# Two extra matmuls ahead of each bank of attention scores

**Profiler page.** The page is one execution under the profiler, slowest core; times in us unless marked ns, Lnnn a source line. Parts: engine busy times, 40 slices in busy tenths (PEclk is TensorE's granted clock), DMA queues, the critical chain, the costliest instruction groups (busy, mean ns, idle before and its releaser), DMA issues.

```text
span 447.4 us, 10831 instructions
## 1 busy us (share of the span) xinstructions
PE 361.4 (81%) x3197; PEld 279.3 (62%) x3198; DVE 315.2 (70%) x702; ACT 198.6 (44%) x390; POOL 205.1 (46%) x243
## 2 busy tenths in 40 slices
PE   0478778787767972655899999999999999999980
PEld 0456556566656751654777777777777777677750
DVE  1899999899999867971986666666666666566650
ACT  1688677776867842012732222222222234233420
POOL 0564554544554430335235555555555444643431
PEclk9975556555565555555999999999999999999995
DMA  7425454454445420022013322222322322313211
GB/s 229 151 104 170 142 155 162 157 208 150 155 152 152 171 91 12 0 94 72 26 16 53 53 47 47 47 47 47 52 53 47 48 38 37 48 37 44 35 20 23
DMA packets 28365, 37.92 MB, mean 85 GB/s; under 512 B 3152, under 2 KB 24784, under 8 KB 28208
## 3 DMA queue, kind: packets, MB, share of 16 engines
q1 hardware_dynamic: 20848, 27.32, 18.8%
q0 software_dynamic: 7488, 10.23, 14.4%
HBM read 28.10 MB, written 9.44 MB: 84 GB/s over the span
## 4 chain that ended last, share of the span: by engine, by line
PE 54%; DVE 25%; issue 7%; POOL 5%; DMA 4%; ACT 2%; DVEq 1%; POOLq 1%; SPq 1%; ACTq 0%
PE bank L1068 23%; PE bank L1093 22%; DVE weights L692 4%; DVE x2n L703 4%; DVE kq L673 3%; PE bank L1039 3%; POOL rstd L459 2%; PE bank L1053 2%; DMA seq_in<-normed_rows,gather_now 2%; DVE x2split L709 2%; DMA b1c<-b_in 1%; DVE seq_in L680 1%; DVE rotary L663 1%; DVE rotary L660 1%; DVE rotary L650 1%
## 5 line engine op out<-in xcount | busy, mean ns | idle before, releaser
L609 ACT ACTIVATE raw<-bank,b1c 128x256 f32<-128x256 f32 (+1 forms) x192 | 72.9, 430 | 142.0 <-PE bank L1068 141.5
L1068 PE MATMUL bank<-rotary,weights 128*128 128x256 bf16 (+1 forms) x1152 | 116.2, 256 | 2.8 <-DVE rotary L873 2.1
L1068 PEld LDWEIGHTS bank<-rotary,weights 128*128 x1152 | 99.4, 98 | 19.9 <-issue 4.4
L530 POOL DMA_INDIRECT out_rows<-context,scatter_now x39 | 63.1, 1618 | 83.3 <-DVE context L913 73.8
L945 PE MATMUL bank<-cstb,kq 128*128 128x128 bf16 x256 | 31.5, 301 | 40.0 <-DVE kq L673 25.5
L465 POOL TENSOR_SCALAR_AFFINE_SELECT masked<-masked 128x512 f32<-128x512 f32 x48 | 43.3, 931 | 38.3 <-ACT masked L556 38.2
L492 POOL DMA_INDIRECT seq_in<-normed_rows,gather_now x39 | 46.3, 1186 | 26.6 <-POOL gather_now L484 20.9
L903 DVE TENSOR_TENSOR context<-bank,raw 128x256 f32<-128x256 f32 x39 | 15.2, 421 | 61.1 <-PE bank L1093 61.1
L1093 PE MATMUL bank<-weights,kq 128*128 x320 | 54.0, 326 | 0.0
L945 PEld LDWEIGHTS bank<-cstb,kq 128*128 128x128 bf16 x256 | 25.8, 138 | 44.0 <-issue 42.4
L1093 PE MATMUL bank<-weights,masked 128*128 x304 | 51.4, 326 | 0.0
(11 more groups left out here) (123 smaller groups left out, 527.1 us busy)
## 6 DMA issues: line engine op xcount, KB each, us to landing
weights<-w_in SPq DMA_DIRECT2D x16, 1024.0 KB, 5.5
seq_in<-x_in SPq DMA_DIRECT2D x16, 128.0 KB, 2.1
context<-ctx_in SPq DMA_DIRECT2D x16, 128.0 KB, 2.1
out_rows<-seq_in SPq DMA_DIRECT2D x16, 128.0 KB, 1.7
normed_rows<-x2split SPq DMA_DIRECT2D x16, 128.0 KB, 1.7
raw<-b_in_ SPq DMA_DIRECT2D x1, 1024.0 KB, 4.7
cst<-const_in_ SPq DMA_DIRECT2D x1, 716.5 KB, 5.4
seq_in<-normed_rows,gather_now POOLq DMA_INDIRECT x39, 3.2
```

The costliest lines, as they stand in the source:

```text
L530: pool.indirect_dma_start(out=out, out_offset=bass.IndirectOffsetOnAxis(ap=scatter_now[tile[2]][:, half:half + 1], axis=0), in_=yout[side] ...
L609: last = nc.scalar.activation(act32[:, c * ROWS:c * ROWS + n], h_ps[pair][:, c % 2 * ROWS:c % 2 * ROWS + n], ACT.Gelu, bias=b1c[:, bass.ds ...
L1068: last = nc.tensor.matmul(h_ps[c // 2][:, c % 2 * ROWS:c % 2 * ROWS + rows], weights[:, bass.ds(e * (8 * CHUNK) + d * 2 * CHUNK + c // 2 * ...
```

**Old kernel.**

| | us |
|---|---|
| median of 3 runs | 446.0 (445.82 to 447.37) |
| the profiled execution | 449.1, its span 447.4 |
| TensorE busy | 361.4 (81%) |
| VectorE busy | 315.2 (70%) |
| ScalarE busy | 198.6 (44%) |
| GpSimd busy | 205.1 (46%) |

**Reference program.**

```python
x = x + jnp.tanh(g_xattn[0]) * _L0_xattn_ref(_layernorm(x, axis=-1), ctx_1024, ctx_1024)
x = x + jnp.tanh(g_ffn[0]) * _L0_ffn_ref(_layernorm(x, axis=-1), L0_ffn_router_w, L0_ffn_w1, L0_ffn_b1, L0_ffn_w2, L0_ffn_b2)

# _L0_xattn_ref: q, k rotated by position, D the causal decay of each head
scores = jnp.einsum('bhsd,bhtd->bhst', q, k) * D[None]
out = jnp.einsum('bhst,bhtd->bhsd', scores, v)

# _L0_ffn_ref
probs = jax.nn.softmax(jnp.einsum('bsd,de->bse', x, router_w), axis=-1)
weights, idx = jax.lax.top_k(probs, TOP_K)      # then normalised: dispatch
h = jax.nn.gelu(jnp.einsum('bsd,edh->besh', x, w1) + b1[None, :, None, :], approximate=False)
out_e = jnp.einsum('besh,ehd->besd', h, w2) + b2[None, :, None, :]
out = jnp.einsum('besd,bse->bsd', out_e, dispatch)
```

**Patch.** Ahead of the four score matmuls of each bank, and behind the wait that frees the bank, TensorE issues two matmuls of the bf16 identity (128 x 128) with four blocks of kT as the moving operand, 512 columns each, into the same bank. The scores then overwrite the bank (`start=True`). No wait and no signal is added or moved. It makes 8 matmuls a sequence, 128 in the kernel.

```diff
+BUSY = 2
...
         def scores(i, n, which):
...
                         if j == 0:
                             pe.wait_ge(outT_ok, t)
                         else:
                             pe.wait_ge(copied, 3 * t + j - 3)
+                    for _ in range(BUSY):
+                        nc.tensor.matmul(sc_ps[j][:, :], identity_b, kT[:, 0:4, :], start=True, stop=True)
                     for g in range(4):
                         at = j // 2 * 4 + g
                         last = nc.tensor.matmul(sc_ps[j][:, g * P:(g + 1) * P], kT[rows, at, :], qT[rows, at, :],
                                                 start=True, stop=True)
                     last.then_inc(score_made, 1)
```

**Estimate beforehand.** The prediction took VectorE to pace the attention stage, with slack in TensorE. From 446.0 us it added 1.5 us for the middle and took off 3 us at the end, giving 444.5 us, between 440 and 452.

**After the run.** Run time went up by 1.7%.

| | before | after |
|---|---|---|
| median | 446.7 us (445.8 to 447.5, 4 runs) | 455.4 us (451.6 to 458.8, 4 runs) |
| the profiled execution, its span | 449.1, 447.4 | 454.2, 452.4 |

The changed kernel is slower: ratio 1.0171, 95% interval 1.0106 to 1.0236. The ratio leaves out the execution of 458.8 us, as it is over 1.5% above the fastest of the same kernel; the other three took 451.6, 454.2 and 456.7 us, and their median is 7.5 us above that of before.

What follows compares the result with a forecast made beforehand.

Steps and rivals of the forecast that it cites:

- no change as the likeliest case: Whole kernel: time within 0.5% of before, chance 0.37, against faster 0.36 and slower 0.27.
- 0.43 us at 1.2 GHz: Each filler matmul of 512 columns: estimated from eight transposes taking 1.01 us; half of it at 2.4 GHz.
- the long step as 10.0 us: Middle of the attention stage: a step for one sequence takes 8.8 or 10.0 us, mean 9.4 us.
- Neither needs TensorE: Middle of the attention stage: VectorE's work and the rstd from GpSimd, the chain's leading lines, do not depend on TensorE.
- A full TensorE does not stay slow: Attention stage: after 4.00 of 4.00 us busy at 68 to 72 us, the clock stood at 0.89 next.
- the 0.1 us a step: Middle of the attention stage: little delay per step from the fillers, +1.5 us in all.
- The mean clock: Attention stage: TensorE's clock goes up and down, around 0.75 on average.
- strongest way to the slower side: Clock at 1.2 GHz for most of the stage, fourteen steps and the tail grow; with half of that, 459 us.
- price of 1.7 us a step: Attention loop: growth of each of fourteen steps if the clock stays at 1.2 GHz, less where it rises.
- The gain of 3 us at the end: End of the stage, 152 to 164.5 us: 3.7 us less at 2.4 GHz, 3.4 more at 1.2; taken as -3 us.
- halved 10.9 us of TensorE's chain: End of the stage: TensorE's 10.9 us at 1.2 GHz become about 5.5 at 2.4 GHz, plus 1.7 of fillers.

**Why the prediction was wrong.**

The forecast was 444.5 us (440 to 452), no change as the likeliest case; it measured 455.4 us (454.2 by the three executions that the ratio of 1.0171 uses). **The main cause of the loss** is that the fillers' time at 1.2 GHz reaches the chain in two places. One is the fill of the pipeline, where no engine has other work (fillers in the first two sequences alone: 450.0 us against 446.5, ratio 1.0088). The other is those steps of the middle in which the clock stays low for 10 to 12 us, so that VectorE, by the traces, has to wait for TensorE's outputs (fillers in sequences 2 to 13 alone: 449.0 us, 1.0062). With the last two sequences' fillers (1.0027, an interval that just includes no change) the parts add up to 1.77%, and the whole change measured 1.71%.

1. **The fill was left out of the sum.** It is one of the two largest errors, with the end of the stage (6). The forecast priced a step of the middle and the end, and took the first sequences for steps like the others. There TensorE's eight fillers and sixteen score matmuls stood alone on the chain: 6.00 us from the first filler to the next transposes, 1.75 us from the scores to the same point before. The fill (from TensorE's first matmul to VectorE's first x2n, the normalised input of the second layer) grew by 4.06 us, from 17.92 to 21.98, in the changed kernel and in the one with fillers in the first two sequences alone. TensorE started at 1.2 GHz, since eight transposes took 1.01 us there, and 0.61 later. The Trainium skill, page "TensorE: Matmul & The Clock Gate", part 1, says that throttled is the default state and activity lifts it, and this trace agrees: the first transposes of the kernel are slow ones.

2. **A filler was priced too low.** The forecast took 0.43 us at 1.2 GHz, so 3.4 us for the eight of a step. In the fill eight of them added 4.95 us to TensorE's work (6.00 us in place of 1.05), of which a wait of 0.71 us hid a part; in the middle six of them added 3.55 us (three banks 4.51 us in place of 0.96). That is about 0.6 us a filler. The columns are most of it. The rest comes with any filler ahead of a bank's scores: with fillers of 64 columns in place of 512 a bank in the fill still took 0.76 us, against 0.26 without fillers, and the fill was 1.07 us longer. The forecast also read the long step as 10.0 us; the steps are 8.8 and 10.4 us, 9.6 on average.

3. **"Neither needs TensorE" failed.** The forecast said so of VectorE's work and of the rstd (the inverse of the spread, by which a row is normalised) that it waits for, and it held while TensorE was early enough: VectorE paces the middle, it worked 18.17 of 20 us before, and nine of twelve steps kept their 8.8 and 10.4 us. A faster TensorE gave the middle nothing. But x2n's rstd is computed from the sum of input and attention output, and that output is TensorE's, transposed behind three banks of scores and their six fillers. In the kernel before VectorE never waited for TensorE from 28 to 152 us. In the changed kernel it waited 0.62 us for these outputs in each of the three long steps and in no other, and in the longest 1.37 us for the router as well. With fillers in sequences 2 to 13 alone the same wait stood in its three long steps and in no other.

4. **"A full TensorE does not stay slow" failed**, and with it the 0.1 us a step. It rested on one pair of windows of 4 us, in which the clock rose after a full one. After the change TensorE was full from 92 to 104 us at 1.2 GHz throughout, and a long step lasted 10.32 us in place of 8.8. The middle lost 3.6 us in twelve steps (three steps 0.8, 0.9 and 1.5 us longer, the others by at most 0.2), where 1.5 us was allowed. The mean clock was forecast well enough (0.75), as rows of 14 us show it between 0.63 and 0.88 from 42 to 154 us; but an average hides that the low clock comes in one piece, and that it comes behind TensorE's wait for the rotated keys and queries, ahead of the longest unbroken run of work. Six such falls stand between 49 and 152 us, each in or just behind such a wait of 1.2 to 2.9 us. In the three that cost time the clock was low for 10 to 12 us; two with 3 to 4 us at the low clock, at 121.5 and 132.0 us, cost nothing. So the forecast's strongest way to the slower side, TensorE pacing steps at 1.2 GHz, came true in three steps of twelve; its price of 1.7 us a step was above the 0.8 to 1.5 us that they cost.

5. **Columns alone do not set the cost of the middle.** With one, two and four fillers a bank in sequences 2 to 13 the ratios were 1.0017, 1.0062 and 1.0047, and twelve steps took 117.4, 119.3 and 116.4 us against 115.5. With four the clock stood at 1.00 in nearly all of the middle, and TensorE's greater work (17.30 of 20 us) fitted beside VectorE's, which never waited for it. The steps of single profiled executions and the overlap of the intervals leave open whether four is better than two; that it is not worse in proportion (5.2 us would have been) is clear, as its interval ends at 3.4 us.

6. **The gain of 3 us at the end was not there.** Fillers in the last two sequences alone gave 447.1 us against 446.5 (0.9999 to 1.0056), so an error of 3.7 us by the medians, as large as that of the fill. The forecast halved 10.9 us of TensorE's chain. Two things took it back. Part of the tail runs fast without fillers as well: the last three steps took 17.6 to 17.9 us in the traces of four kernels with no fillers there, 17.81 us with fillers there alone, and 19.45 us only in the profiled execution of before, on which the forecast rested. And once TensorE is fast, others end last. From the chain of the changed kernel (start, duration, what):

```profile
158.97 0.49 ACT kq L563
...
159.88 1.02 ACT kq L565
160.90 1.89 ACT weights L550 x2
...
163.58 0.50 ACT masked L557
```

Here ScalarE's copies and its share of the weights fill about 5 us, which the forecast had given to TensorE.

What stays open: why the clock stayed low for 10 to 12 us in three steps and for 3 to 4 us in others, with TensorE full in both; what the four executions at 450 us with four fillers a bank did; and how the 1.6 us that fillers of 64 columns in place of 512 still cost (448.1 us against 446.5) divide between the fillers' place ahead of the scores and the clock, beyond the 1.07 us in the fill.

**What to carry to other kernels.**

Before adding work to an engine with slack, price it in the fill and the drain of the pipeline, where there is no slack, as well as in the steady step: here that was half of the loss. Then ask what the pacing engine needs from the one with slack, also by way of a third, and how late that may come: no wait in the trace before says only that it was in time there. Making an engine faster that waits for another lengthens its wait; where the clock falls behind such a wait, as here, look at what runs directly behind it at the low clock, and not at the mean. And one rise of a clock in one execution is no rule for how soon it rises.

**What the runs showed of the hardware.**

The granted clock stayed at 0.50 while TensorE was full from 92 to 104 us of the changed kernel. In the kernel before it stood at 0.53 over 68 to 72 us, with TensorE full, and at 0.89 in the next 4 us.

The clock's column of the windows can read 1.00 while TensorE is slow, at the start of a trace: from 14 to 28 us it gives 1.00 for the changed kernel, while sixteen transposes took 1.89 us there (eight took 0.61 later) and two fillers with their four scores 1.51 us, the same as at 92 to 98 us under 0.50. The durations of like matmuls are the safer clock.

Behind scores, two fillers of 512 columns took 0.97 us of the chain at the low clock and 0.54 at the high one; behind the output transposes they took 0.85 and 0.43 us. The Trainium skill, page "TensorE: Matmul & The Clock Gate", part 1, gives a start-to-start of 426.7 and 215.7 ns for 512 columns. Twice that, an estimate from the page, is 0.85 and 0.43 us: the pairs behind the output transposes agree, and those behind scores took 0.1 us more.

Four score matmuls of 64 rows took 0.54 us of the chain between fillers at 1.2 GHz, and sixteen in a row 1.05 us.
